# Down weights of the experts on 128 partitions, their last 48 rows in block-diagonal products

## Chip, cores and metric

The kernel runs on one core of one Trainium2 chip. The metric is the device time of one execution in microseconds (us); the times given are the median, the lowest and the highest of several runs. One more execution was recorded by the hardware profiler, and all rows below are from it.

## Reference

x has 2 x 1024 tokens of 256 features. The computation is a macaron block:

```python
x = x + 0.5 * ffn(layernorm(x))
x = x + attention(layernorm(x))
x = x + 0.5 * ffn(layernorm(x))

# ffn: 64 experts, top 6 for each token, 32 slots for each expert, plus a shared expert
buf = tokens of each expert                       # [64, 32 (+1), 256]
g = einsum("ech,ehi->eci", buf, w_gate)           # 256 -> 176
u = einsum("ech,ehi->eci", buf, w_up)
y = einsum("eci,eih->ech", silu(g) * u, w_down)   # 176 -> 256
ffn = sum over a token's slots of weight * y  +  silu(h @ sw_gate) * (h @ sw_up) @ sw_down
```

The attention is a segmented linear attention with 16 heads (delta update, causal in segments of 64); the change does not touch it. All numbers are float32.

## The kernel before

The function `ffn(f, acc)` is called for f = 0 and f = 1, with the attention between the two calls. Each call holds one block with a hand-written order of instructions for each engine: SP issues the loads, GpSimd (POOL) the gathers and scatters, TensorE (PE), ScalarE (ACT) and VectorE (DVE) compute, and semaphores join them.

A call first normalises x, computes the router's logits and the top 6, and builds for each expert a list of up to 32 tokens; beside it runs most of the shared expert. Then the expert stage takes the 64 experts in 16 groups (NG) of four (GE): four experts with 32 slots (CAP) fill 128 rows. For each group c:

- `load_group` (SP) loads gate, up and down weights into a ring of six buffers (RING). The first four sets have memory of their own; sets 4 and 5 lie in memory of the routing stage (`route`, `xw`), so that the groups that use them first can load only when that is done. From group 6 on, the load of group g waits for `down_psum` (its buffer is free, line 275) and until the gate and up weights of group g-1 have landed (line 253), and its down weights wait until those of g-1 have (line 260).
- the gather (POOL, line 303) brings the group's 128 token rows; `tokensT` and `copy_tokens` transpose them.
- `gate_up` multiplies with tiles of 32 columns of the array, one for each expert; `gate_silu` (ACT) and `hidden` (DVE) make the hidden rows `hid`, 128 slots x 176.
- `hiddenT` transposes the hidden rows and `copy_hidden` copies them to `hT`. The 176 features don't fit on 128 partitions. They are cut into features 0 to 95 and features 80 to 175, two pieces of 96 (HI) that overlap by 16.
- `down` multiplies: for each piece and each of the four experts one matmul with a tile of 32 columns. The 16 overlapping rows of the second piece must count once, so rows 0 to 15 of the second half of every down buffer are set to zero: by DVE ahead of its first work for sets 0 to 3 (line 540), and after routing for sets 4 and 5 (lines 641 and 643). PE waits for all six with `spare_zero`.
- `outputs` (DVE) weighs the rows, `dedup` (PE) sums those of the same token in the group, `copy_sum` (ACT) copies them, and a scatter (POOL, line 324) adds them to the result in DRAM. Each scatter waits for the one before. The gather of group g+4 is issued ahead of the scatter of group g.

In the second call, after scatter 12 (ADD_AT), two more transfers add a part of the shared expert's result, and POOL waits for them.

Of the kernel before, what the change touches and what calls it, by code (L numbers as in the profile page):

```python
# [13 lines left out]
ALU = mybir.AluOpType  # L14
# [3 lines left out]
P = 128  # L18
B, S, D = 2, 1024, 256
# [7 lines left out]
E, TOPK, FI, CAP = 64, 6, 176, 32  # L27
SI = 2 * FI
EPS = 1e-5
GE = P // CAP  # L30
NG = E // GE
RING = 6
# [1 line left out]
EARLY = 8  # L34
LATE_AT = 1
ADD_AT = 12
HI = 96
HO = FI - HI
ROW = D + E
EP = E + 2  # L40
BLK = 4 * P
# [10 lines left out]
def macaron_kernel(nc, x_in, Wq, Wk, Wv, Wo, betas, gate_w, w_gate, w_up, w_down, sw_gate, sw_up, sw_down,  # L52
                   c_mats, c_small, c_key, out):
    top = ExitStack()
    with top:
        def sem(name):
            return top.enter_context(nc.semaphore(name))

        def sb(scope, name, shape, dt=F32):
            return scope.enter_context(nc.sbuf_tensor(name, shape, dt))  # L60
# [12 lines left out]
        ident, causal, lower = mats[:, 0, :], mats[:, 1, :], mats[:, 2, :]  # L73
        small = sb(top, "small", [P, GE + 1])
        own_expert, spare_row = small[:, 0:GE], small[:, GE:GE + 1]
# [6 lines left out]
        bank = [psum[:, i, :] for i in range(8)]  # L82
# [65 lines left out]
        table_done, tok_stored, tok_loaded, row_loaded = (sem(n) for n in ("table_done", "tok_stored", "tok_loaded", "row_loaded"))  # L148
# [4 lines left out]
        sh_psum, sh_silu, sh_hid, sh_down, sh_sum = (sem(n) for n in (  # L153
            "sh_psum", "sh_silu", "sh_hid", "sh_down", "sh_sum"))
        acc_init, zero_row, zero_done = sem("acc_init"), sem("zero_row"), sem("zero_done")
        spare_zero, acc_added = sem("spare_zero"), sem("acc_added")
        w_loaded = [sem(f"w_loaded{i}") for i in range(RING)]
        wd_loaded = [sem(f"wd_loaded{i}") for i in range(RING)]
        gu_psum, ex_silu, ex_hid, hT_psum, hT_ready, down_psum, y_ready, same_ready, dedup_psum, sum_ready, scattered = (sem(n) for n in (
# [3 lines left out]
        def ffn(f, acc):  # L163
            with ExitStack() as scope:
# [37 lines left out]
                shh = [sb(scope, f"shh{f}{i}", [P, 3, BLK]) for i in range(2)]  # L202
                wg = [sb(scope, f"wg{f}{i}", [P, GE, KC, FI]) for i in range(RING - 2)]
                wu = [sb(scope, f"wu{f}{i}", [P, GE, KC, FI]) for i in range(RING - 2)]
                wd = [sb(scope, f"wd{f}{i}", [HI, GE, 2, D]) for i in range(RING - 2)]
                NW = GE * KC * FI
                for spare in (route, xw_flat):
                    wg.append(spare[:, 0:NW].rearrange("p (e k i) -> p e k i", e=GE, k=KC))
                    wu.append(spare[:, NW:2 * NW].rearrange("p (e k i) -> p e k i", e=GE, k=KC))
                    wd.append(spare[0:HI, 2 * NW:2 * NW + 2 * GE * D].rearrange("p (e j d) -> p e j d", e=GE, j=2))  # L210
                eg = [sb(scope, f"eg{f}{i}", [P, FI]) for i in range(2)]
                hid = [sb(scope, f"hid{f}{i}", [P, FI]) for i in range(2)]
                hT = [sb(scope, f"hT{f}{i}", [HI, 2, P]) for i in range(2)]
                zrow = tok_row[0:1, 0:ROW]
                block = scope.enter_context(nc.Block())
                g0 = f * NG
                HALF = NT // 2

                def w_count(g):
                    per = sum(1 for k in range(NG) if k % RING == g % RING)  # L220
                    return 32 * (f * per + g // RING + 1)

                def xg_count(g):
                    return 16 * (f * (NG // XR) + g // XR + 1)
# [10 lines left out]
                def _(sp):  # L235
# [15 lines left out]
                    def load_group(g, r):  # L251
                        if g >= RING:
                            sp.wait_ge(w_loaded[(g - 1) % RING], w_count(g - 1))
                        nc.sync.dma_start(wg[r][:, :, :, :], w_gate[bass.ds(g * GE, GE), :, :].rearrange(
                            "e (p k) i -> p e k i", k=KC)).then_inc(w_loaded[r], 16)
                        nc.sync.dma_start(wu[r][:, :, :, :], w_up[bass.ds(g * GE, GE), :, :].rearrange(
                            "e (p k) i -> p e k i", k=KC)).then_inc(w_loaded[r], 16)
                        if g >= RING:
                            sp.wait_ge(wd_loaded[(g - 1) % RING], w_count(g - 1))
                        nc.sync.dma_start(wd[r][:, :, 0, :], w_down[bass.ds(g * GE, GE), 0:HI, :].rearrange(  # L260
                            "e p d -> p e d")).then_inc(wd_loaded[r], 16)
                        nc.sync.dma_start(wd[r][HI - HO:HI, :, 1, :], w_down[bass.ds(g * GE, GE), HI:FI, :].rearrange(
                            "e p d -> p e d")).then_inc(wd_loaded[r], 16)

                    for g in range(NG):
                        if g == RING - 2:
# [70 lines left out]
                def _(pe):  # L337
# [9 lines left out]
                    for t in range(NT):  # L347
                        pe.wait_ge(xnT_ready, f * NT + t // 2 + 1)
                        for k in range(KC):
                            mm = nc.tensor.matmul(bank[2 + t // HALF][:, (t % HALF) * E:(t % HALF + 1) * E],  # L350
                                                  xnT[:, k, t * P:(t + 1) * P], gateT[:, k, :],
                                                  start=(k == 0), stop=(k == KC - 1))
# [79 lines left out]
                    def hiddenT(c):  # L432

                        pe.wait_ge(ex_hid, g0 + c + 1)
                        for j in range(2):
                            mm = nc.tensor.transpose(bank[7][0:HI, j * P:(j + 1) * P], hid[c % 2][:, j * HO:j * HO + HI], ident)
                        mm.then_inc(hT_psum, 1)

                    def down(c):
                        pe.wait_ge(hT_ready, g0 + c + 1)  # L440
                        if c:
                            pe.wait_ge(y_ready, g0 + c)
                        pe.wait_ge(wd_loaded[c % RING], w_count(c))
                        for j in range(2):
                            for e in range(GE):
                                mm = nc.tensor.matmul(bank[4][e * CAP:(e + 1) * CAP, 0:D],  # L446
                                                      hT[c % 2][:, j, e * CAP:(e + 1) * CAP],
                                                      wd[c % RING][:, e, j, :],
                                                      start=(j == 0), stop=(j == 1), tile_position=(0, e * CAP))
                        mm.then_inc(down_psum, 1)  # L450

                    def dedup(c):

# [5 lines left out]
                    pe.wait_ge(key_ready, 2 * (f + 1))  # L459
                    pe.wait_ge(sh_sum, 8 * f + 4)  # L460
                    pe.wait_ge(sh_hid, 12 * f + EARLY)
                    pe.wait_ge(spare_zero, RING * (f + 1))
                    tokensT(0)
                    tokensT(1)
                    gate_up(0)
# [17 lines left out]
                def _(act):  # L483
# [25 lines left out]

                    def copy_hidden(c):  # L510
                        act.wait_ge(hT_psum, g0 + c + 1)
                        nc.scalar.copy(hT[c % 2][:, :, :], bank[7][0:HI, 0:2 * P].rearrange("p (j t) -> p j t", j=2)).then_inc(hT_ready, 1)

                    def copy_sum(c):
                        act.wait_ge(dedup_psum, g0 + c + 1)
# [20 lines left out]

                @block.vector
                def _(dve):
                    for r in range(RING - 2):
                        nc.vector.memset(wd[r][0:HI - HO, :, 1, :], 0.0).then_inc(spare_zero, 1)  # L540
                    nc.vector.memset(ep[:, :, E:EP], -1.0).then_inc(sentinel, 1)
                    ln_vector(dve, 2 * f, xw, 1 if f == 0 else None)
                    def shared(u):
# [94 lines left out]
                    dve.wait_ge(mask_psum, 2 * (f + 1))  # L638
                    dve.wait_ge(key_ready, 2 * (f + 1))
                    dve.wait_ge(gw_ready, f + 1)  # L640
                    nc.vector.memset(wd[RING - 2][0:HI - HO, :, 1, :], 0.0).then_inc(spare_zero, 1)
                    dve.wait_ge(table_done, 16 * (f + 1))
                    nc.vector.memset(wd[RING - 1][0:HI - HO, :, 1, :], 0.0).then_inc(spare_zero, 1)

                    def destinations(n):

# [25 lines left out]
                    def hidden(c):  # L672
                        dve.wait_ge(ex_silu, g0 + c + 1)
                        nc.vector.tensor_tensor(hid[c % 2][:, :], eg[c % 2][:, :], bank[2][:, FI:2 * FI],  # L674
                                                ALU.mult).then_inc(ex_hid, 1)

                    def weigh(c):

# [778 lines left out]
```

## Time and profile before

| | us |
|---|---|
| median of 3 runs | 1343.91 |
| lowest and highest | 1342.62, 1353.76 |
| profiled execution, its own time | 1345.2 |
| its span, first to last instruction | 1343.3 |

| engine | busy us | share of the span |
|---|---|---|
| PE, matmuls | 1135.2 | 85% |
| PE, weight loads | 917.9 | 68% |
| DVE | 793.3 | 59% |
| ACT | 573.1 | 43% |
| POOL | 490.1 | 36% |

The shares are means over stages of different kinds. The page's mean DMA rate over the whole span is 88 GB/s, over the two expert stages (some 110 us each) it is three times that. The first block lasts to about 210 us, the attention from there to about 1130 us, and the second block to the end.

### The profile page before, as it was taken

To read this page: it belongs to the slowest core of one execution; us is meant where nothing else is said; L and a number is where in the kernel's file an instruction comes from. 1 tells how busy PE (TensorE), PEld (TensorE's weight loads), DVE (VectorE), ACT (ScalarE), POOL (GpSimd) and SP (SyncE) were. 2 spreads that over 40 slices of the span, in tenths; PEclk is the share of its full clock that TensorE was granted. 3 is DMA by queue.
4 is the path that set the end of the run, shared out by engine and by line. 5 is a ranking of instruction groups with operands and counts; after the bars stand their busy time and mean duration, and the time that the engine had idled before them with its cause. 6 is when DMAs were issued, how large, how long until landed. Compare 5 with 4: busy or idle time off the path is not lost. (4 is left out here: it accounts for less than half of the span.)

```text
span 1343.3 us, 25585 instructions
## 1 busy us (share of the span) xinstructions
PE 1135.2 (85%) x9364; PEld 917.9 (68%) x9364; DVE 793.3 (59%) x2320; ACT 573.1 (43%) x1560; POOL 490.1 (36%) x656
## 2 busy tenths in 40 slices
PE   5978651569999999999999999999999972987862
PEld 4535431448888888888888888888888852654541
DVE  6743115447777776777777777777777634753310
ACT  3111111435655556555556565555565521312110
POOL 0122330124535445445444454454544520013332
PEclk9988775889999999999999999999999997898976
DMA  9799945000000000000000000000000105979983
GB/s 301 233 279 273 277 99 172 22 16 2 17 4 18 21 1 22 21 1 21 21 1 21 21 1 21 21 1 21 21 1 6 52 16 170 263 222 290 287 218 51
DMA packets 101035, 118.50 MB, mean 88 GB/s; under 512 B 5664, under 2 KB 96816, under 8 KB 100656
## 3 DMA queue, kind: packets, MB, share of 16 engines
q1 hardware_dynamic: 91024, 94.81, 25.3%
q0 software_dynamic: 9888, 22.06, 6.4%
q8 instruction: 76, 1.25, 0.4%
q14 instruction: 47, 0.39, 0.1%
HBM read 98.99 MB, written 17.86 MB: 87 GB/s over the span
## 5 line engine op out<-in xcount | busy, mean ns | idle before, releaser
L861 POOL TENSOR_TENSOR addend<-vraw,nb_head 64x512 f32<-64x512 f32 x128 | 163.6, 1278 | 206.8 <-ACT vraw L1159 201.7
L1173 ACT COPY mem<-bank 128x258 f32<-128x258 f32 x240 | 90.0, 375 | 303.6 <-PE bank L1034 283.1
L1024 PE MATMUL bank<-mem,sg_kq 128*128 128x129 f32 x1024 | 165.8, 284 | 6.3 <-ACT mem L1173 6.3
L1338 DVE SCALAR_TENSOR_TENSOR outs<-bank,rden,addend 128x128 f32<-128x128 f32 x512 | 156.5, 347 | 9.8 <-DVE rden L1333 0.8
L1034 PE MATMUL bank<-outs,pad 128*128 128x129 f32 x960 | 153.6, 282 | 8.4 <-DVE outs L1338 8.3
L887 POOL COPY outs<-outs 64x256 f32<-64x256 f32 x128 | 50.3, 393 | 295.9 <-DVE outs L1338 294.5
L1034 PEld LDWEIGHTS bank<-outs,pad 128*128 128x128 f32 x960 | 134.6, 190 | 27.5 <-issue 11.2
L1024 PEld LDWEIGHTS bank<-mem,sg_kq 128*128 128x128 f32 x1024 | 137.9, 191 | 16.0 <-ACT mem L1173 9.9
L961 PE MATMUL bank<-wv,xnT 128*128 128x128 f32 x1024 | 144.5, 275 | 3.2 <-DVE addend L1321 3.2
L879 POOL TENSOR_TENSOR pad<-neg_sk,own_half 128x256 f32<-128x256 f32 x240 | 142.0, 609 | 4.7
L1055 PE MATMUL bank<-wo,x_sb 128*128 128x256 f32 x512 | 138.0, 380 | 1.3 <-ACT x_sb L1181 1.3
L961 PEld LDWEIGHTS bank<-wv,xnT 128*128 128x128 f32 x1024 | 132.1, 191 | 6.3 <-DVE addend L1321 4.1
L1321 DVE TENSOR_TENSOR addend<-bank,rr 64x256 f32<-64x256 f32 x256 | 107.4, 420 | 45.7 <-PE bank L1006 41.6
L941 PE MATMUL bank<-xnT_hi,wqk_hi 128*128 128x512 f32 x256 | 114.6, 447 | 11.6 <-DVE xnT_lo L1393 7.9
L941 PE MATMUL bank<-xnT_lo,wqk_hi 128*128 128x512 f32 x256 | 102.9, 402 | 0.0
L941 PE MATMUL bank<-xnT_hi,wqk_lo 128*128 128x512 f32 x256 | 102.9, 402 | 0.0
L1333 DVE RECIPROCAL rden<-bank 128x2 f32<-128x2 f32 x256 | 43.7, 171 | 87.4 <-PE bank L1024 78.5
L1151 ACT ACTIVATE prob<-qraw,sh 128x64 f32<-128x64 f32 x256 | 85.9, 336 | 11.9 <-DVE sh L1301 5.2
L1055 PEld LDWEIGHTS bank<-wo,x_sb 128*128 128x128 f32 x512 | 84.2, 190 | 6.2 <-issue 1.5
L674 DVE TENSOR_TENSOR hid<-eg,bank 128x176 f32<-128x176 f32 x32 | 10.8, 338 | 119.9 <-ACT eg L508 119.9
L1181 ACT COPY x_sb<-bank 128x256 f32<-128x256 f32 x128 | 77.9, 610 | 0.6 <-PE bank L1046 0.6
L1262 DVE TENSOR_SCALAR prob<-bank 128x512 f32<-128x512 f32 x64 | 44.3, 692 | 47.5 <-PE bank L941 47.4
(171 smaller groups left out, 2052.4 us busy)
## 6 DMA issues: line engine op xcount, KB each, us to landing
wg<-in_w_gate SPq DMA_DIRECT2D x24, 704.0 KB, 6.1
wu<-in_w_up SPq DMA_DIRECT2D x24, 704.0 KB, 9.1
wd<-in_w_down SPq DMA_DIRECT2D x24, 384.0 KB, 7.5
wd<-in_w_down SPq DMA_DIRECT2D x24, 320.0 KB, 9.5
dispatch_table<-xw POOLq DMA_DIRECT2D x2, 2560.0 KB, 12.5
out_x<-x_sb POOLq DMA_DIRECT2D x6, 512.0 KB, 7.8
route<-in_w_gate SPq DMA_DIRECT2D x4, 704.0 KB, 5.3
route<-in_w_up SPq DMA_DIRECT2D x4, 704.0 KB, 8.0
```

Of the source, the lines that this page charges most:

```text
L861: nc.gpsimd.tensor_tensor(addend[r][rows, t0:t0 + 4, half, :], vraw[rows, :, :], nb_head[r][rows, :].unsqueeze(1).broadcast_to([SEG, 4, DV ...
L879: nc.gpsimd.tensor_tensor(pad[s % PADS][:, :, :], neg_sk[r][:, s // 2:NT:NT // 2, :], own_half[:, s % 2:s % 2 + 1].unsqueeze(2).broadcast_ ...
L941: mm = nc.tensor.matmul(out, a[r][:, w, k, :], b[:, k, cols], start=(n == 0), stop=(n == 3 * KC - 1))
L961: mm = nc.tensor.matmul(bank[2][:, t * P:(t + 1) * P], xnT[:, k, tt:tt + P], wv[r][:, k, :], start=(k == 0), stop=(k == KC - 1))
L1024: mm = nc.tensor.matmul(bank[3][:, b * BM:b * BM + MV], sg_kq[r][:, b * (NT // 2) + s // 2, (s % 2) * P:(s % 2 + 1) * P], state[:, b, :], ...
L1034: mm = nc.tensor.matmul(bank[4][:, b * BM:b * BM + MV], pad[s % PADS][:, b, :], outs[s % 4][:, b, :], start=(s == 0 and b == 0), stop=True ...
L1055: mm = nc.tensor.matmul(bank[7][:, 0:D], attT[r][:, c * P:(c + 1) * P], wo[:, c, :], start=(c == 0), stop=(c == ROWG - 1))
L1151: nc.scalar.activation(segs(prob)[:, t, :], segs(smask)[:, t, :], ACT.Exp, bias=sh[:, t:t + 1], scale=SCALE, accum_out=rs[:, t:t + 1]).the ...
L1173: nc.scalar.copy(mem[:, :, :], bank[4][:, :].rearrange("p (b c) -> p b c", c=BM)[:, :, 0:MV]).then_inc(mem_ready, 1)
L1181: nc.scalar.copy(dst[:, :, :, u, :, :], src[:, :, :, 1 - u, :].rearrange("p b m (n c) -> p b m n c", c=ROWG)).then_inc(attT_ready, 1)
L1321: nc.vector.tensor_tensor(addend[r][other, t0 + m:t0 + 4:2, g, :], bank[2 + 4 * g][rows, 0:2 * P].rearrange("p (j c) -> p j c", c=P), rr[r ...
L1338: nc.vector.scalar_tensor_tensor(outs[s % 4][:, b, 0:DV], rd[:, b, 0:DV], rden[:, b:b + 1], addend[r][:, b * (NT // 2) + s // 2, s % 2, :] ...
```

## The change

The down weights of a group are loaded as a bulk and two tails. The bulk is rows 0 to 127 of the 176 of each of the four experts, to 128 partitions. The tails are the last 48 rows (FT): rows 128 to 159 of the four experts (TA = 32) stacked on 128 partitions, and rows 160 to 175 (TB = 16) stacked on 64. No row is loaded twice and no zeros are kept, so the memsets and their semaphore go.

For the tails to be multiplied for all four experts at once, the hidden rows of a slot must stand only in the place of its own expert. DVE builds such a matrix `tail`, 128 slots x 192: for each expert the last 48 features times 2 times `own_expert`, which is 0.5 for the expert of the slot and 0 otherwise. PE transposes features 0 to 127 of `hid` and the two parts of `tail`, so `hT` has three pieces, and the down product is four matmuls with tiles of 32 columns (features 0 to 127) and two full ones that add the tails.

```diff
-                wd = [sb(scope, f"wd{f}{i}", [HI, GE, 2, D]) for i in range(RING - 2)]
+                wd = [sb(scope, f"wd{f}{i}", [P, GE + 2, D]) for i in range(RING - 2)]
...
+                tail = [sb(scope, f"tail{f}{i}", [P, GE * FT]) for i in range(2)]
+                hT = [sb(scope, f"hT{f}{i}", [P, 3, P]) for i in range(2)]
...
-                            sp.wait_ge(wd_loaded[(g - 1) % RING], w_count(g - 1))
-                        nc.sync.dma_start(wd[r][:, :, 0, :], w_down[bass.ds(g * GE, GE), 0:HI, :].rearrange(
-                            "e p d -> p e d")).then_inc(wd_loaded[r], 16)
-                        nc.sync.dma_start(wd[r][HI - HO:HI, :, 1, :], w_down[bass.ds(g * GE, GE), HI:FI, :].rearrange(
-                            "e p d -> p e d")).then_inc(wd_loaded[r], 16)
+                            sp.wait_ge(wd_loaded[(g - 1) % RING], wd_count(g - 1))
+                        experts = slice(g * GE, (g + 1) * GE)
+                        nc.sync.dma_start(wd[r][:, 0:GE, :], w_down[experts, 0:P, :].rearrange("e p d -> p e d")
+                                          ).then_inc(wd_loaded[r], 16)
+                        nc.sync.dma_start(wd[r][:, GE, :], w_down[experts, P:P + TA, :]
+                                          ).then_inc(wd_loaded[r], 16)
+                        nc.sync.dma_start(wd[r][0:GE * TB, GE + 1, :], w_down[experts, P + TA:FI, :]
+                                          ).then_inc(wd_loaded[r], 16)
...
                         pe.wait_ge(ex_hid, g0 + c + 1)
-                        for j in range(2):
-                            mm = nc.tensor.transpose(bank[7][0:HI, j * P:(j + 1) * P], hid[c % 2][:, j * HO:j * HO + HI], ident)
-                        mm.then_inc(hT_psum, 1)
+                        nc.tensor.transpose(bank[7][:, 0:P], hid[c % 2][:, 0:P], ident)
+                        pe.wait_ge(tail_ready, g0 + c + 1)
+                        tails = tail[c % 2][:, :]
+                        nc.tensor.transpose(bank[7][:, P:2 * P], tails[:, 0:P], ident)
+                        nc.tensor.transpose(bank[7][0:GE * TB, 2 * P:3 * P], tails[:, P:GE * FT], ident).then_inc(hT_psum, 1)
...
-                        for j in range(2):
-                            for e in range(GE):
-                                mm = nc.tensor.matmul(bank[4][e * CAP:(e + 1) * CAP, 0:D],
-                                                      hT[c % 2][:, j, e * CAP:(e + 1) * CAP],
-                                                      wd[c % RING][:, e, j, :],
-                                                      start=(j == 0), stop=(j == 1), tile_position=(0, e * CAP))
-                        mm.then_inc(down_psum, 1)
+                        for e in range(GE):
+                            nc.tensor.matmul(bank[4][e * CAP:(e + 1) * CAP, 0:D],
+                                             hT[c % 2][:, 0, e * CAP:(e + 1) * CAP],
+                                             wd[c % RING][:, e, :],
+                                             start=True, stop=False, tile_position=(0, e * CAP), skip_group_check=True)
+                        nc.tensor.matmul(bank[4][:, 0:D], hT[c % 2][:, 1, :], wd[c % RING][:, GE, :],
+                                         start=False, stop=False, skip_group_check=True)
+                        nc.tensor.matmul(bank[4][:, 0:D], hT[c % 2][0:GE * TB, 2, :], wd[c % RING][0:GE * TB, GE + 1, :],
+                                         start=False, stop=True, skip_group_check=True).then_inc(down_psum, 1)
...
-                    pe.wait_ge(spare_zero, RING * (f + 1))
...
-                        nc.scalar.copy(hT[c % 2][:, :, :], bank[7][0:HI, 0:2 * P].rearrange("p (j t) -> p j t", j=2)).then_inc(hT_ready, 1)
+                        nc.scalar.copy(hT[c % 2][:, :, :], bank[7][:, 0:3 * P].rearrange("p (j t) -> p j t", j=3)).then_inc(hT_ready, 1)
...
-                    for r in range(RING - 2):
-                        nc.vector.memset(wd[r][0:HI - HO, :, 1, :], 0.0).then_inc(spare_zero, 1)
...
-                    nc.vector.memset(wd[RING - 2][0:HI - HO, :, 1, :], 0.0).then_inc(spare_zero, 1)
-                    dve.wait_ge(table_done, 16 * (f + 1))
-                    nc.vector.memset(wd[RING - 1][0:HI - HO, :, 1, :], 0.0).then_inc(spare_zero, 1)
...
+                        dve.wait_ge(ex_hid, g0 + c + 1)
+                        for i0, n, o in ((P, TA, 0), (P + TA, TB, GE * TA)):
+                            mm = nc.vector.scalar_tensor_tensor(
+                                tail[c % 2][:, o:o + GE * n].rearrange("p (e i) -> p e i", e=GE),
+                                hid[c % 2][:, i0:i0 + n].unsqueeze(1).broadcast_to([P, GE, n]), 2.0,
+                                own_expert.unsqueeze(2).broadcast_to([P, GE, n]), ALU.mult, ALU.mult)
+                        mm.then_inc(tail_ready, 1)
```

## Rows read from the trace of the kernel before

**Rows 1.** The page, the span in 40 slices: busy tenths of the DMA engines.

```profile
DMA  9799945000000000000000000000000105979983
```

**Rows 2.** Windows, both expert stages: busy by engine, PEclk, DMA share, GB/s.

```profile
75.00:178.00 103.00, 77.50 (x740) 46.16 (x732) 31.73 (x137) 18.42 (x53) 28.43 (x23) 0.85 1.03 272
1205.00:1303.00 98.00, 73.85 (x730) 45.45 (x730) 31.10 (x137) 18.00 (x52) 28.53 (x23) 0.90 1.04 283
```

**Rows 3.** Waits of SP's queue, second stage: us in total, times, longest.

```profile
SPq L253 <- DMA wu<-in_w_up: 36.3, 7, 6.3
SPq L260 <- DMA wd<-in_w_down: 13.0, 7, 2.2
...
SPq L272 <- DMA xg<-dispatch_table,src_i: 6.4, 1, 6.4
```

**Rows 4.** Timeline of SP, second block: start us, us, gate loads of single groups.

```profile
1145.77 1.64 SPq L254 DMA_DIRECT2D wg<-in_w_gate  x1
...
1152.83 2.73 SPq L254 DMA_DIRECT2D wg<-in_w_gate  x1
...
1192.41 0.39 SPq L254 DMA_DIRECT2D route<-in_w_gate  x1
...
1221.28 0.39 SPq L254 DMA_DIRECT2D wg<-in_w_gate  x1
...
1290.52 0.39 SPq L254 DMA_DIRECT2D wg<-in_w_gate  x1
```

**Rows 5.** Windows of one microsecond, second block; the last two columns are DMA.

```profile
1123.00:1124.00 1.00, 0.00 (x0) 0.00 (x0) 0.00 (x0) 0.00 (x0) 0.00 (x0) 0.50 1.09 384
...
1142.00:1143.00 1.00, 0.00 (x0) 0.00 (x0) 0.86 (x5) 0.00 (x0) 0.00 (x0) 0.50 1.06 368
...
1146.00:1147.00 1.00, 1.00 (x7) 0.81 (x5) 1.00 (x5) 0.57 (x2) 0.00 (x0) 0.50 1.14 223
...
1153.00:1154.00 1.00, 1.00 (x11) 1.00 (x11) 0.00 (x0) 0.00 (x0) 0.00 (x0) 1.00 1.19 239
...
1231.00:1232.00 1.00, 1.00 (x20) 0.71 (x16) 0.00 (x0) 0.00 (x0) 0.82 (x1) 0.50 0.94 226
```

**Rows 6.** Chain that ended last, second block: start us, us, what.

```profile
1130.64 0.91 DVE wd L540
...
1134.81 5.20 DVE ln_st L99 x16
...
1194.15 7.16 DMA xg<-dispatch_table,src_i
...
1305.57 1.52 PE bank L446 x16
```

**Rows 7.** Timeline of POOL, second stage: scatters 0, 10, 11, 12 and the last gather.

```profile
1220.92 1.69 POOL L324 DMA_INDIRECT out_x<-keys,dst_i  x1 [9.24 <-DMA out_x<-x_sb]
...
1303.09 1.59 POOL L324 DMA_INDIRECT out_x<-keys,dst_i  x1 [5.62 <-DMA out_x<-keys,dst_i]
1304.98 0.99 POOL L303 DMA_INDIRECT xg<-dispatch_table,src_i  x1 [0.30 <-issue]
1308.40 1.59 POOL L324 DMA_INDIRECT out_x<-keys,dst_i  x1 [2.44 <-ACT keys L518]
1313.01 1.57 POOL L324 DMA_INDIRECT out_x<-keys,dst_i  x1 [3.01 <-DMA out_x<-keys,dst_i]
```

**Rows 8.** Timeline of DVE, start of the first block.

```profile
6.76 1.41 DVE L99 BATCH_NORM_STATS2 ln_st<-x_sb 128x6 f32<-128x256 f32 x4 [0.28 <-DMA x_sb<-in_x]
```

**Rows 9.** Groups by line, 1200 to 1343 us: busy us, mean ns, idle before.

```profile
L377 PE MATMUL bank<-swd,shh 128*128 128x256 f32 (+1 forms) x48 | 11.0, 379 | 0.0
...
L512 ACT COPY hT<-bank 96x256 f32<-96x256 f32 x16 | 5.9, 371 | 2.8 <-PE bank L436 2.8
...
L674 DVE TENSOR_TENSOR hid<-eg,bank 128x176 f32<-128x176 f32 x16 | 5.4, 338 | 57.2 <-ACT eg L508 57.2
...
L688 DVE TENSOR_SCALAR keys<-tok_row,tok_col 128x128 f32<-128x128 f32 x16 | 4.4, 278 | 0.0
```

More of the change, by code:

```diff
@@ L36 @@
 ADD_AT = 12
-HI = 96
-HO = FI - HI
+FT = FI - P
+TA = 32
+TB = FT - TA
 ROW = D + E
@@ L155, in macaron_kernel @@
         acc_init, zero_row, zero_done = sem("acc_init"), sem("zero_row"), sem("zero_done")
-        spare_zero, acc_added = sem("spare_zero"), sem("acc_added")
+        tail_ready, acc_added = sem("tail_ready"), sem("acc_added")
         w_loaded = [sem(f"w_loaded{i}") for i in range(RING)]
@@ L209, in ffn @@
                     wu.append(spare[:, NW:2 * NW].rearrange("p (e k i) -> p e k i", e=GE, k=KC))
-                    wd.append(spare[0:HI, 2 * NW:2 * NW + 2 * GE * D].rearrange("p (e j d) -> p e j d", e=GE, j=2))
+                    wd.append(spare[:, 2 * NW:2 * NW + (GE + 2) * D].rearrange("p (e d) -> p e d", d=D))
                 eg = [sb(scope, f"eg{f}{i}", [P, FI]) for i in range(2)]
                 hid = [sb(scope, f"hid{f}{i}", [P, FI]) for i in range(2)]
-                hT = [sb(scope, f"hT{f}{i}", [HI, 2, P]) for i in range(2)]
+                tail = [sb(scope, f"tail{f}{i}", [P, GE * FT]) for i in range(2)]
+                hT = [sb(scope, f"hT{f}{i}", [P, 3, P]) for i in range(2)]
                 zrow = tok_row[0:1, 0:ROW]
@@ L221, in w_count, with wd_count @@
                     return 32 * (f * per + g // RING + 1)
+                def wd_count(g):
+                    return w_count(g) // 32 * 48
                 def xg_count(g):
@@ L442, in down @@
                             pe.wait_ge(y_ready, g0 + c)
-                        pe.wait_ge(wd_loaded[c % RING], w_count(c))
-                        for j in range(2):
-                            for e in range(GE):
-                                mm = nc.tensor.matmul(bank[4][e * CAP:(e + 1) * CAP, 0:D],
-                                                      hT[c % 2][:, j, e * CAP:(e + 1) * CAP],
-                                                      wd[c % RING][:, e, j, :],
-                                                      start=(j == 0), stop=(j == 1), tile_position=(0, e * CAP))
-                        mm.then_inc(down_psum, 1)
+                        pe.wait_ge(wd_loaded[c % RING], wd_count(c))
+                        for e in range(GE):
[7 more added lines that the diff above has]
+                                         start=False, stop=True, skip_group_check=True).then_inc(down_psum, 1)
                     def dedup(c):
```

## The prediction

> **What bounds the kernel now.** I read the page first: its slices show the DMA engines full at both ends of the span and idle in the middle [rows 1]. The middle is attention, which the change does not touch; the ends are the two feed-forward blocks. The windows over the two expert stages give 103 and 98 us in which the mean DMA share is 1.03 and 1.04, while PE is busy for 77.5 and 73.9 us, DVE for a third and ACT for a fifth [rows 2]. So the stage is a transfer stage. The waits of the DMA-issuing SP queue say the same from the other side: in the second stage the large ones are for the weights of the group before to land (lines 253 and 260), and none is at line 275, for a free buffer [rows 3]. From the first to the last gate load of the steady stretch (groups 7 to 15) SP needs 69.2 us, 8.66 us a group [rows 4].
>
> Then the single-microsecond windows, for what a group's transfers do. Gate and up weights stream at 363 to 370 GB/s, the down weights at 223 to 239 [rows 5]; 1408 KB at 368 and 704 KB at 230 make 3.9 + 3.1 = 7.0 us, which is the spacing of the gate loads where nothing else runs (7.06 us) [rows 4]. Rows of the same 1 KB written to all 128 partitions (x for the second block) went at 384 GB/s [rows 5]. So the down transfers, to 96 and 80 partitions, are the slow part.
>
> Last the chain of waits and GpSimd's timeline. The end of the second block is not set by the weights but by the 16 scatters, each of which waits for the one before [rows 6, 7]. They come 8.2 us apart while weights load (82.2 us for 10) and 4.6 us when nothing loads [rows 7]. The weights are some groups ahead: the load of group 15 is issued at 1290.5, its gather only at 1305.0 [rows 4, 7]. A later end of the loads therefore does not move the end one for one.
>
> **The change part by part.**
>
> **Memsets of line 540.** They are on the chain of the second block: four of 0.91 us with 0.16 us between them, and the layer norm starts at 1134.8 instead of 1130.6 [rows 6]. What follows is compute up to the gathers, so 4.3 us go, all of it. In the first block the next thing late is x: statistics on its second part wait until 6.76 us for the load [rows 8], so nothing goes. The two later memsets (lines 641, 643) go too, with PE's wait for `spare_zero`; PE then waits for the gather, which landed at 1201.3 [rows 6]. Nothing.
>
> **Bulk of the down weights.** 512 KB to 128 partitions with both sides led by the partition, like the gate weights: 0.524 MB at 368 GB/s = 1.4 us.
>
> **The two tails, 128 + 64 KB.** Every weight transfer of the kernel before is led on both sides by 80, 96 or 128 rows. Each tail is led in DRAM by 4 experts (their rows are not adjacent) and in SBUF by 128 or 64 partitions. I take it that each is split by the count of 4 and so runs on four of the 16 engines, the same four for both; no row shows such a transfer, so I bound it. Each engine gets 48 KB (49.2 kB). One engine's share of the fast rows is 368/16 = 23 GB/s, of the slow ones 223/16 = 14 GB/s [rows 5]: 2.1 to 3.5 us. These four engines then need 1.4 + 2.1 to 3.5 = 3.5 to 4.9 us for a group's down weights where all 16 need 3.1 us now: +0.4 to +1.8 us. SP issues the next group only when the last engine is done, so the slowest engines set the pace. I take +1.5, near the slow end, because the slow row is the one with writes to fewer than 128 partitions, and a tail's four engines are at any moment on still fewer.
> What the pages say of this stands apart. The Trainium skill, "DMA: Bandwidth & Descriptors", section "Why a DMA increments its semaphore by 16 and not by 1", has a transfer use the largest count of engines up to 16 that divides the slowest dimension of both sides: 4 here, against 16 for 80, 96 and 128 rows. By that rule the sum is the one made here; without it, the second rival below. The Trainium skill, "SBUF — State Buffer", section "Door 1: The DMA port swizzle", lets bandwidth follow the ports that the partitions reach, and partitions 32 apart share one; the trace agrees for 96 and 80 rows (223 to 239 GB/s). By it two of the four engines would meet on the same port, and the tails would take the 3.5 us; with +1.8 in place of +1.5 the sum below ends at +26 us.
>
> Groups 0 to 3 load during routing, and the next gate load comes 39.6 us after that of group 3 [rows 4], where a group takes 7: the up to 7 us that four groups add are hidden. The other 12 groups of each block count: 24 x 1.5 = 36 us (24 x 0.4 = 10 to 24 x 1.8 = 43). SP issues one DMA more a group, some 0.4 us [rows 4]; behind it stands only a load that waits for landings anyway.
>
> **How much of that reaches the end.** If the scatters keep their 8.2 us, each microsecond that the loads last longer replaces unloaded scatters by loaded ones: 1 - 4.6/8.2 = 0.44 us. If they stretch with the groups, because their packets stand behind a longer queue on those four engines, it is 1. I take 0.7: 36 x 0.7 = 25 us (4 to 43 at the ends).
>
> **Compute of a group.** DVE: two more operations; one of 128x128 from SBUF takes 0.28 us [rows 9], together with the half-size second one about 0.5. PE: three transposes for two (+0.2); the down product takes 1.52 us for 16 passes now, 95 ns each, and a full-width pass of 256 columns 11.0/48 = 229 ns: 8 x 95 + 4 x 229 = 1.68, +0.16 [rows 6, 9]. ACT: 384 columns in the place of 256, whose copy takes 371 ns [rows 9], at most half more, +0.1 to +0.2. In all 1.0 us a group; the bounds are 0.7 (the operations half as dear) and 1.4 (each as dear as the costliest like it). It lies under the waits: DVE idles 57 us of the second stage before `hid` [rows 9], and the chain of the stage holds none of these steps between scatters. PE's new wait for `tail_ready` stands ahead of the late shared pieces and the next group's token transposes, which wait for gathers. I cost it at nothing; uncovered it would be 32 x 1.0 = 32 us.
>
> **Sum.** Span 1343.3, profiled execution 1345.2: +25 - 4.3 = +21, so 1366. The median of the runs, 1343.9, is 1.3 below the profiled execution: 1365.
>
> **The rivals.**
> First, the longer loads stay covered: tails at the fast rate and scatters at their old spacing. 24 x 0.4 x 0.44 - 4.3 = 0: 1344. For it: the lead of the weights at the end [rows 4, 7]. Against: the scatters' own spacing doubles under load [rows 7], so they feel the queue.
> Second, the other side: the tails use all 16 engines. All 704 KB then go at the fast rate, 2.0 us for 3.1, at most 24 x 1.1 x 0.44 = 12 us besides the memsets, 1328. But SP asks for the next group only when the one before has landed, and where the down weights end now the queue already thins (0.94 busy at 226 GB/s) [rows 3, 5]; most of the saving becomes idle queue. With a third of it: 1344 - 4 - 4 = 1336. It decides as soon as one tail lands no later than a bulk transfer. For it speaks that 80 and 96 rows used every engine (shares over 1.1) [rows 5]; against, that a count of 4 has nothing there to be split by 16.
> Third, the added second of compute per group becomes the bound: 1344 - 4 + 32 = 1372. Against it the idle times above.
>
> **How the numbers follow.** Forecast 0.65 (1352 to 1385 within it), first rival 0.17, second 0.13, third 0.05. The range 1334 to 1385 takes in the first rival, most of the second and the bounds of the forecast up to a transfer of 1 for the whole +1.8. Within 1% (13.4 us, about what a measurement of this kernel tells from no change) lie 1330.5 to 1357.3. Faster: a quarter of the second rival and a little from the memsets, 0.05. Within: the rest of that rival, the first, and the low quarter of the forecast, 0.32. Slower: 0.63.
>
> **What would show it.** Right: in the stages the DMA share falls clearly below 1 (12 engines wait for four) while the rate falls under 272 and 283 GB/s; SP's gate loads come about 10 us apart; its waits at line 260 grow beyond 13 us; the scatters under load are 9 us or more apart; lines 540 to 643 are gone and layer norm starts at once. Wrong: gate loads 8.7 us apart or less and a tail that lands with the bulk (second rival), or PE and DVE waiting for `tail` ahead of the scatters (third). What would upset all: a scatter spacing that falls although the loads last longer.

## The result and the profile after

The changed kernel takes 1335.48 us (median of nine runs, 1333.8 to 1339.9), the kernel before 1345.38 in the same measurement (nine runs, 1342.62 to 1353.76). The ratio is 0.9923, interval 0.9903 to 0.9943: about 10 us faster. A second series gave 0.9916 [0.9888, 0.9943] (label e0_again). The forecast was +21 us: the time moved the other way. The span of the profiled execution is 1333.4 us (1343.3 before).

I cut the two spans at the same events. "Scatter spacing" is the mean over scatters 0 to 8 of a stage, "gate load spacing" the mean over groups 7 to 15, each for the first and the second block, in us, from the start times in the two timelines. Attention starts with DVE's copy to `seg_mask`, the second block with SP's load of the router weights (`gate_sb`).

| | before | after |
|---|---|---|
| scatter spacing, blocks 1 / 2 | 8.54 / 8.13 | 7.88 / 7.79 |
| gate load spacing, blocks 1 / 2 | 8.97 / 8.66 | 9.00 / 9.14 |
| block 1, from the gate load of group 4 to attention | 147.4 | 141.4 |
| attention | 919.3 | 923.0 |
| block 2, its start to the gate load of group 4 | 62.1 | 57.5 |
| block 2, from there to scatter 15 | 143.2 | 140.4 |

So 6.0 us come from the first expert stage, 4.6 from ahead of the gathers of the second block, 2.8 from its expert stage, and attention gives 3.7 back. The second profile of the same kernel (e0_again) has 59.6 us in the place of 57.5, so one profile fixes the 4.6 to some 2 us.

The views that answer to the rows of before, first the chain of waits of the kernel after: the layer norm's statistics of the second block are the first thing on it, at 1128.14 instead of 1134.81 after four memsets [rows 6].

```profile
1128.14 5.23 DVE ln_st L100 x16
```

The two expert stages as windows (busy time of PE, PEld, DVE, ACT and POOL, granted clock, DMA share, GB/s). The share is 0.89 where it was 1.03 and 1.04 [rows 2], at nearly the same rate as before in the first block (273 for 272 GB/s) and 270 for 283 in the second: part of the engines idle, and the others pass more bytes in their busy time.

```profile
75.00:178.00 103.00, 87.98 (x745) 52.61 (x742) 39.07 (x170) 21.04 (x55) 31.10 (x25) 0.92 0.89 273
1200.00:1300.00 100.00, 85.47 (x761) 51.60 (x753) 38.56 (x167) 21.34 (x56) 32.67 (x26) 0.96 0.89 270
```

Single microseconds of the second block of after. The first is gate and up rows. In the second nearly all packets are of 1 KB, the bulk of a group's down rows: 347 GB/s where the old down loads had 223 to 239 [rows 5]. In the third tails run beside the next gate loads, and all of it comes to 247. In the last, in the steady stretch, SP has issued the next gate load only just before, and what runs is nearly a tail by itself: 86 GB/s at a share of 0.29, which is the time of 4.6 engines, 19 GB/s each.

```profile
1140.00:1141.00 1.00, 1.00 (x6) 0.71 (x5) 1.00 (x5) 0.73 (x2) 0.00 (x0) 0.50 1.06 366
...
1142.00:1143.00 1.00, 1.00 (x7) 0.72 (x5) 0.00 (x0) 0.73 (x2) 0.00 (x0) 0.60 1.09 347
...
1144.00:1145.00 1.00, 1.00 (x12) 1.00 (x10) 0.00 (x0) 0.89 (x2) 0.00 (x0) 1.00 1.09 247
...
1231.00:1232.00 1.00, 1.00 (x30) 0.87 (x33) 0.56 (x1) 0.67 (x2) 0.79 (x1) 1.00 0.29 86
```

Waits of SP's queue in the second stage of after (total us, times, longest). The old 36.3 + 13.0 = 49.3 us [rows 3] are 22.8 + 21.3 = 44.1: the wait has moved from the gate and up weights to the down weights, as forecast, but SP does not wait longer in all.

```profile
SPq L266 <- DMA wd<-in_w_down: 22.8, 7, 4.0
SPq L258 <- DMA wu<-in_w_up: 21.3, 7, 3.4
```

POOL's timeline in the second stage of after, scatters 0, 8, 10, 11 and 15; in brackets the idle time ahead and who ended it. Scatters 0 to 10 take 76.75 us for 82.2 before [rows 7]. After scatter 10 the order turns: 35.65 us for the last five, 32.5 before. In after SP issues the last tail at 1290.2 us, together with scatter 10; in before its last load went out at 1294.0, 9 us ahead of that scatter.

```profile
1213.41 1.68 POOL L332 DMA_INDIRECT out_x<-keys,dst_i  x1 [7.78 <-DMA out_x<-x_sb]
...
1275.70 1.59 POOL L332 DMA_INDIRECT out_x<-keys,dst_i  x1 [5.02 <-DMA out_x<-keys,dst_i]
...
1290.16 1.59 POOL L332 DMA_INDIRECT out_x<-keys,dst_i  x1 [3.78 <-DMA out_x<-keys,dst_i]
...
1298.36 1.59 POOL L332 DMA_INDIRECT out_x<-keys,dst_i  x1 [5.31 <-DMA out_x<-keys,dst_i]
...
1325.81 1.56 POOL L332 DMA_INDIRECT out_x<-keys,dst_i  x1 [3.05 <-DMA out_x<-keys,dst_i]
```

Groups by line of after, 1200 us to the end: the added or grown operations. `tail` costs 2 x 255 ns a group, the copy of `hT` 478 ns where it took 371 [rows 9], and DVE still idles 42 us ahead of `hid` (57 before).

```profile
L523 ACT COPY hT<-bank 128x384 f32<-128x384 f32 x15 | 7.2, 478 | 2.6 <-PE bank L447 2.6
L684 DVE SCALAR_TENSOR_TENSOR tail<-hid,small 128x128 f32<-128x128 f32 (+1 forms) x30 | 6.4, 255 | 0.5
...
L680 DVE TENSOR_TENSOR hid<-eg,bank 128x176 f32<-128x176 f32 x15 | 5.1, 337 | 42.2 <-ACT eg L519 42.2
```

### The profile page after: what moved, and what is told of

It is laid out like the page before. It is cut to its first block and busy times, and to the rows that moved or that the text cites. A ratio compares the mean times of both kernels' runs of the same rounds, so it can differ in the third digit from the quotient of the medians.

```text
span 1333.4 us, 25479 instructions
## 1 busy us (share of the span) xinstructions
PE 1159.6 (87%) x9268; PEld 932.7 (70%) x9268; DVE 798.0 (60%) x2372; ACT 578.3 (43%) x1560; POOL 490.1 (37%) x656
```

## The experiments

Three series, each beside its own runs of the kernel before (medians 1348.06, 1347.38 and 1346.64 us); ratios are against those. In the expectations, Q is the theory that a scatter stands behind the weight packets queued in front of it, so that its spacing follows how much is queued; W is that the end follows the time at which the weights have all landed. What each run gave, in the terms of the table above:

| run | ratio to before | scatter spacing 1 / 2 | gate spacing 1 / 2 |
|---|---|---|---|
| e0_again (the change) | 0.9916 | 7.74 / 7.66 | 9.00 / 9.06 |
| e1_sixteen | 0.9864 | 7.67 / 7.86 | 8.19 / 7.86 |
| e5_tails_once | 0.9796 | 7.73 / 7.07 | 7.56 / 7.41 |
| e6_two | 1.0190 | 7.86 / 7.73 | 11.60 / 11.70 |
| e2_memset_late | 0.9967 | 8.67 / 7.96 | 9.35 / 8.79 |
| e4_double | 0.9883 | 7.77 / 7.88 | 9.25 / 9.15 |
| e7_128_48 | 0.9837 | 7.74 / 7.66 | 7.91 / 8.32 |
| e8_bulk96 | 0.9899 | 8.36 / 8.15 | 8.50 / 8.84 |
| e3_deeper | 0.9807 | 7.28 / 7.59 | 7.97 / 7.90 |
| e7_again | 0.9882 | 8.07 / 8.14 | 8.28 / 8.14 |
| e9_shallow7 | 0.9967 | 7.71 / 7.51 | 10.63 / 10.46 |
| e10_shallow1 | 0.9926 | 6.96 / 7.59 | 10.13 / 9.56 |

### First series: what do the tails cost?

**e0_again**: the changed kernel as it is.

> The changed kernel once more, for how much a second profile of it differs: scatters under load 7.6 to 7.9 us apart, gate loads 8.9 to 9.2, attention (start of the second block less end of the first) 919 to 923 us, 1333 to 1338 us.

1337.41 us, 0.9916 [0.9888, 0.9943]. The result holds in a second series, and so do both spacings, to 0.14 us.

**e1_sixteen**: the tails' rows are written with row ahead of expert, so that both sides of each tail are led by 32 or 16 rows, and DVE builds the tail matrix in the same order.

```
-nc.sync.dma_start(wd[r][:, GE, :], w_down[experts, P:P + TA, :]
+nc.sync.dma_start(wd[r][:, GE, :], w_down[experts, P:P + TA, :].rearrange("e p d -> p e d")
...
-    tail[...].rearrange("p (e i) -> p e i", e=GE), hid[...].unsqueeze(1)..., own_expert.unsqueeze(2)...
+    tail[...].rearrange("p (i e) -> p i e", e=GE), hid[...].unsqueeze(2)..., own_expert.unsqueeze(1)...
```

> The tails are laid out with the row ahead of the expert (partition 4*row + expert), so that both sides of their transfers lead with 128/32 and 64/16 and can be split over 16 engines; the tail matrix is built in the same order. Theory Q (queue): scatters come closer together because the down rows now go to all 128 partitions at full packet rate, so the queue that a scatter's packets stand behind is shorter; the four-engine tails cost some 0.5 us a group. It expects packets under 512 B at 6176 (5408 with four engines), gate loads 8.6 us apart or less (9.0 and 9.1 in the changed kernel), scatters under load 7.7 us apart or less, and a time of 1322 to 1331 us. Rival I (idle engines): scatters come closer because 12 engines are free while four carry the tails. It expects scatters 8.2 to 8.6 us apart again and 1337 to 1345 us.

1328.84 us, 0.9864 [0.9822, 0.9906]. That the tails of the change run on four engines, and these on sixteen, is inferred from the page's count of small packets. Its line of e1:

```profile
DMA packets 101548, 118.50 MB, mean 89 GB/s; under 512 B 6176, under 2 KB 97328, under 8 KB 101168
```

and of after:

```profile
DMA packets 100780, 118.50 MB, mean 89 GB/s; under 512 B 5408, under 2 KB 96560, under 8 KB 100400
```

Against e0_again of the same series e1 is 0.5% faster, some 7 us (the intervals just overlap), and its gate loads are 0.8 and 1.2 us closer. That is the price of the four engines. The DMA share of the stage comes back with it (0.99 over the row below, 0.92 in the change over the same 70 us), and the scatter spacing stays within 0.2 us of e0_again, where rival I wanted 8.2 us or more: twelve idle engines are not what lets the scatters through. Windows over part of the second stage of e1:

```profile
1200.00:1270.00 70.00, 64.87 (x537) 39.48 (x537) 31.93 (x139) 15.51 (x41) 23.18 (x19) 0.98 0.99 317
```

**e5_tails_once**: leaves out the tail loads of all groups but the first six of each block, so that later groups multiply stale tails.

```
 nc.sync.dma_start(wd[r][:, 0:GE, :], ...)
+if g >= RING:
+    return
 nc.sync.dma_start(wd[r][:, GE, :], ...)
```

> The tails are loaded for the first six groups of a block alone, and later groups multiply with old ones: 192 KB less for each of ten groups. It shows what the four-engine tails cost in all. Theory Q expects gate loads 8.3 us apart or less, scatters 7.3 us apart or less, and 1318 to 1328 us. Rival I expects scatters 8.2 us or more apart, since nothing keeps 12 engines free, and 1335 us or more.

1318.78 us, 0.9796 [0.9753, 0.984]. Without the tails the gate loads are 1.44 and 1.65 us closer than in e0_again of its series, and 18.6 us go. Ten groups of each block load no tails, so 10 x (1.44 + 1.65) = 31 us of loads give 0.6 of it back. The scatters come 7.73 and 7.07 us apart, where Q wanted 7.3 or less: a miss in the first block.

**e6_two**: each tail as two transfers that are led by 2 experts.

```
+for h in range(2):
+    pair = slice(g * GE + 2 * h, g * GE + 2 * h + 2)
+    nc.sync.dma_start(wd[r][2 * TA * h:2 * TA * (h + 1), GE, :], w_down[pair, P:P + TA, :]
...
```

> Each tail is loaded as two transfers led by 2 experts, so that two engines carry what four carried: a dose twice as large. Theory Q expects some 2.4 us more for the down weights of a group on these two engines (48 more packets of 1 KB at some 50 ns), gate loads 11 us or more apart, scatters 9 us or more apart and 1355 to 1385 us. Rival I expects 14 engines free for longer and scatters 7.7 us apart or less, at most 1345 us.

1371.35 us, 1.019 [1.0148, 1.0233]. The gate loads come 2.6 us further apart than in the change. If the doubled load of each engine in use costs one more tail's time, a group's tails on four engines take about 2.6 us. The scatters, which Q wanted at 9 us or more, stay at 7.7 to 7.9 until the weights themselves become late. POOL's timeline of e6, second stage, scatters 0, 8 and 11: from scatter 9 to 12 POOL waits for `keys`, the product of the group, no longer for the scatter before.

```profile
1231.09 1.68 POOL L336 DMA_INDIRECT out_x<-keys,dst_i  x1 [7.37 <-DMA out_x<-x_sb]
...
1292.92 1.59 POOL L336 DMA_INDIRECT out_x<-keys,dst_i  x1 [4.86 <-DMA out_x<-keys,dst_i]
...
1324.53 1.59 POOL L336 DMA_INDIRECT out_x<-keys,dst_i  x1 [10.17 <-ACT keys L533]
```

### Second series: what brings the scatters closer?

**e2_memset_late**: the kernel before, with the four memsets of line 540 behind the layer norm.

```
-for r in range(RING - 2):
-    nc.vector.memset(wd[r][0:HI - HO, :, 1, :], 0.0).then_inc(spare_zero, 1)
 ln_vector(dve, 2 * f, xw, 1 if f == 0 else None)
+for r in range(RING - 2):
+    nc.vector.memset(...)
```

> The kernel before, its four memsets of line 540 moved behind the layer norm on DVE, where DVE waits for PE. If they cost 4.3 us on the path of the second block, the time is 4.3 us shorter, 1339 to 1342 us, and the second block reaches its first ring-4 load 57 to 58 us after its start (62.0 before). Rival: what follows them waits for something else, and less than 1 us goes.

1344.31 us, 0.9967 [0.9939, 0.9995], which is 4.4 us of 1347.38 (0.7 to 8.2). In the profile the second block reaches the gate load of group 4 after 57.7 us instead of 62.1, from the load at line 244 to the one at line 254 (SP's timeline of e2):

```profile
1135.98 0.52 SPq L244 DMA_DIRECT2D gate_sb<-in_gate_w  x1
...
1193.65 0.38 SPq L254 DMA_DIRECT2D route<-in_w_gate  x1
```

So the profile shows the 4.3 us that were forecast for the memsets, and the times agree within a wide interval. The rest of the gain is not theirs: the scatters of e2 are no closer than before (8.67 and 7.96 us).

**e4_double**: DVE's two `tail` operations twice, once into a spare buffer.

```
-for i0, n, o in ((P, TA, 0), (P + TA, TB, GE * TA)):
+for to, i0, n, o in ((to, *x) for to in (spare_tail, tail) for x in (...)):
```

> The changed kernel, with the two operations that build the tail matrix issued twice (once into a spare tile): some 0.5 us more on DVE for each of 32 groups. If the added compute is covered, the time is that of the changed kernel within 3 us (1333 to 1338). If it lies on the path, 16 us more.

1336.33 us, 0.9883 [0.9831, 0.9935], no slower than the change, where 16 us more were to be expected if it lay on the path. DVE's part of the added compute is covered.

**e7_128_48**: the kernel before with the first piece of 128 rows and the second of 48 rows, at partitions 0 to 47, each led by its rows; no memsets, no zeros, no block-diagonal product.

```
-HI = 96
+HI = 128
...
-nc.sync.dma_start(wd[r][HI - HO:HI, :, 1, :], ...
+nc.sync.dma_start(wd[r][0:HO, :, 1, :], ...
...
-    hT[c % 2][:, j, e * CAP:(e + 1) * CAP], wd[c % RING][:, e, j, :],
+    hT[c % 2][0:(HI, HO)[j], j, e * CAP:(e + 1) * CAP], wd[c % RING][0:(HI, HO)[j], e, j, :],
...
```

> The load form alone, without block-diagonal products: features 0 to 127 and 128 to 175 as the two pieces of the kernel before, the second on 48 partitions for each expert, loaded by 16 engines; no memsets, no tail matrix. Theory Q expects most of the gain: scatters 7.6 to 8.1 us apart, since 512 of 704 KB go at the full rate and 192 KB to 48 partitions go slower, and 1328 to 1338 us. Rival F (the block-diagonal product is what gains) expects scatters 8.2 us or more apart and 1338 to 1345 us.

1326.75 us, 0.9837 [0.9778, 0.9895]. As fast as e1 without any of the change's compute, and beyond e2, which has only the memsets out of the way (the intervals don't meet): the gain is in how the rows are loaded, not in the product of four experts' last rows, and the compute of that product does not show in the time.

**e8_bulk96**: e1, with the bulk load cut at partition 96. Bytes, product and order stay; each group has one transfer more.

```
-nc.sync.dma_start(wd[r][:, 0:GE, :], w_down[experts, 0:P, :].rearrange("e p d -> p e d")
+for lo, hi in ((0, 96), (96, P)):
+    nc.sync.dma_start(wd[r][lo:hi, 0:GE, :], w_down[experts, lo:hi, :].rearrange("e p d -> p e d")
```

> The kernel with the 16-engine tails, but the bulk of the down weights is issued as two transfers, to partitions 0 to 95 and 96 to 127. Bytes, places in memory, engines and compute are the same; only the set of partitions that one transfer reaches is changed. Theory Q (a transfer to 96 partitions moves its rows slower, and the scatters stand behind that) expects the down rows under 260 GB/s again in part, scatters under load 8.0 to 8.6 us apart (7.65 and 7.69 without the cut) and 1334 to 1342 us. Rival F (the shorter spacing is from another part of the change) expects 7.6 to 7.8 us and 1326 to 1332 us.

1337.96 us, 0.9899 [0.9847, 0.9951]; e1, in the series before, had 0.9864, and the two intervals overlap. The trace is clearer. Two microseconds of e8's second block in which such a load passes: the slow rate is back, at 1.13 to 1.15 busy (e1 moves 341 GB/s at 1.04 from 1145 to 1146 us).

```profile
1144.00:1145.00 1.00, 0.95 (x7) 0.98 (x8) 0.00 (x0) 0.66 (x2) 0.00 (x0) 1.00 1.15 221
1145.00:1146.00 1.00, 1.00 (x11) 1.00 (x11) 0.00 (x0) 0.98 (x3) 0.00 (x0) 1.00 1.13 200
```

With it the scatter spacing is back too, 8.36 and 8.15 (POOL's timeline of e8, scatters 0 and 8 of the second stage: 65.2 us for eight):

```profile
1217.68 1.69 POOL L333 DMA_INDIRECT out_x<-keys,dst_i  x1 [7.75 <-DMA out_x<-x_sb]
...
1282.87 1.59 POOL L333 DMA_INDIRECT out_x<-keys,dst_i  x1 [7.84 <-DMA out_x<-keys,dst_i]
```

### Third series: the length of the queue

**e3_deeper**: e1, where a group's gate load waits for the gate and up weights of the group two before.

```
-sp.wait_ge(w_loaded[(g - 1) % RING], w_count(g - 1))
+sp.wait_ge(w_loaded[(g - 2) % RING], w_count(g - 2))
```

> The kernel with the 16-engine tails; a group's gate and up loads wait for those two groups before in place of one, so the queue of weight transfers is longer, with the same packets. Theory Q expects scatters under load further apart, 8.2 us or more (7.65 and 7.69 with the shorter queue), although the weights land sooner (gate loads 7.5 us apart or less), and no gain: 1326 to 1338 us. Rival W (the end follows the weights) expects a gain of 5 us or more: 1316 to 1324 us.

1318.55 us, 0.9807 [0.9755, 0.9859]: by its median the fastest version with the whole computation, faster than both kernels. More is queued at any moment, and Q wanted the scatters at 8.2 us or more and no gain; they came 7.28 and 7.59 us apart, so that this part of Q falls. The gate loads came 7.97 and 7.90 us apart, not the 7.5 or less that it expected. W, which wanted a gain of 5 us or more, has it. POOL's timeline of e3, scatters 0, 8 and 15 of the second stage:

```profile
1204.32 1.69 POOL L332 DMA_INDIRECT out_x<-keys,dst_i  x1 [7.68 <-DMA out_x<-x_sb]
...
1265.02 1.59 POOL L332 DMA_INDIRECT out_x<-keys,dst_i  x1 [4.69 <-DMA out_x<-keys,dst_i]
...
1308.75 1.56 POOL L332 DMA_INDIRECT out_x<-keys,dst_i  x1 [2.90 <-DMA out_x<-keys,dst_i]
```

and the windows over its second stage, where the engines move 342 GB/s at a share of 1.06 (e1: 317 at 0.99):

```profile
1200.00:1270.00 70.00, 63.37 (x531) 38.52 (x530) 28.19 (x121) 14.71 (x38) 23.43 (x18) 0.95 1.06 342
```

**e9_shallow7** and **e10_shallow1**: e7 and e1 with one more wait ahead of the gate load, for all the down weights of the group before, so that less is queued.

```
 sp.wait_ge(w_loaded[(g - 1) % RING], w_count(g - 1))
+sp.wait_ge(wd_loaded[(g - 1) % RING], w_count(g - 1))
```

(in e10 the count is `wd_count(g - 1)`)

> The kernel with 128 + 48 rows and no block-diagonal product; a group's gate loads also wait until the down weights of the group before have landed, so the queue is shorter and runs empty between groups. Theory Q expects scatters under load 7.3 us apart or less (7.72 and 7.79 without the wait) although gate loads are 9 us or more apart, and 1316 to 1327 us, as long as the weights still come ahead of the gathers. Rival W expects 5 us or more lost: 1331 to 1345 us.

> The same added wait in the kernel with 16-engine tails and the block-diagonal product. Theory Q: scatters 7.3 us apart or less (7.65 and 7.69 without), 1318 to 1329 us. Rival W: 1333 to 1345 us.

1342.95 us, 0.9967 [0.9941, 0.9992], and 1336.97, 0.9926 [0.9899, 0.9952]: slower than e7_again (same series) and than e1 (another series, the intervals just overlap). Q expected a gain, W the loss. The scatters hardly come closer in three of the four stages (7.71, 7.51 and 7.59; 6.96 in the first block of e10), and the loads, 9.6 to 10.6 us apart, make the products late. Two scatters of e9's first block, whose long waits are for `keys` and not for a scatter:

```profile
182.74 1.58 POOL L325 DMA_INDIRECT ffn_sum<-keys,dst_i  x1 [8.05 <-ACT keys L517]
192.85 1.55 POOL L325 DMA_INDIRECT ffn_sum<-keys,dst_i  x1 [8.53 <-ACT keys L517]
```

**e7_again**: e7 in this series.

> The kernel with 128 + 48 rows once more, beside the one with the added wait: 1324 to 1332 us.

1328.37 us, 0.9882 [0.9831, 0.9934]; the first run's 0.9837 lies inside. Its scatters, at 8.07 and 8.14, are wider than in the first profile of the same kernel (7.74 and 7.66): one profile fixes a spacing to no better than 0.5 us here.

## Why the prediction was wrong, by its own steps

**Memsets, compute: right.** The stretch with the memsets lost 4.6 us in the profile (2.5 in e0_again), and they gave 4.4 by themselves (e2, 0.7 to 8.2); 4.3 were forecast. The added compute is hidden (e4; e7, which has none of it, is no faster than e1), as costed; third rival out. In the first block nothing went ahead of the gate load of group 4 (63.6 us in both profiles), as forecast. PE's new wait shows nowhere among the releasers of the scatters of after.

**Bulk and tails: the mechanism was right, the size was not.** The bulk runs at 347 GB/s, near the forecast 368. The tails do run on four engines, by the small packets and the share of 0.29 in a microsecond with little but tails. By the Trainium skill, "DMA: Bandwidth & Descriptors", section "Why a DMA increments its semaphore by 16 and not by 1", the count of 4 that leads them allows just that; the trace agrees, by the 768 packets that e1 adds. But my +1.5 holds 3.2 us for 192 KB of tails (1.4 + 3.2 against 3.1), near the slow bound of 3.5. By the rate of the microsecond at 1231, 196.6 kB at 86 GB/s, they take 2.3 us, and by e6's 2.6 us longer groups about 2.6: near the fast bound of 2.1. So the group's down weights need 1.5 (0.524 MB at 347 GB/s) + 2.3 to 2.6 us, +0.7 to +1.0 against 3.1; the gate loads came only 0.03 and 0.48 us further apart, 0.26 in the mean, for +1.5 forecast. My low bound, +0.4, was the better value. With it the forecast's share of 0.7 still gives a slower kernel than measured, 24 x 0.4 x 0.7 - 4.3 = +2.4 us, so the size of the tails is not all that was wrong.

By the Trainium skill, "SBUF — State Buffer", section "Door 1: The DMA port swizzle", partitions 32 apart can share a port, from which I had estimated that engines meet on one and the tails take the 3.5 us; the trace does not bear that out in the steady stretch. There the tails' 1 KB packets took 54 ns in the mean at 1231 us and 51 at 1232, and those of the bulk 51 at 1142. Only ahead of the gathers, beside gate loads, did they take 78 ns (247 GB/s in all at 1144 us), and there the gate packets slowed too, from 65 to 97 ns. I had also read the slow loads to 96 and 80 partitions as agreeing with that section. By its table both sets still reach all 16 ports, the even ones with more partitions than the odd ones, so an uneven load of the ports would fit their 223 to 239 GB/s, the number of ports would not; no run here tests which.

**How much of longer loads reaches the end: right at its low end, not at the 0.7 I took.** Between kernels of the first series 24 steady groups that are 2.6 us longer (e6 against e0_again: 63 us of loads) cost 34 us, 0.54; 1.0 us shorter (e1) 24 us of loads and 8.6 us, 0.36; e5 0.6. I had 0.44 to 1.

**The step that failed** is the assumption under that share: "If the scatters keep their 8.2 us" or stretch. They did neither; they came closer. I had even written that such a spacing would upset all, and gave it no chance. Scatters 0 to 10 took 7.4 and 5.4 us less in the two blocks (mean spacing 8.60 and 8.22 before, 7.85 and 7.67 after), and the five behind them 0.9 and 3.2 us more. In the terms of the forecast: while loads last 86 and 82 us, 86/7.85 - 86/8.60 = 0.96 and 82/7.67 - 82/8.22 = 0.72 more scatters are done, and each saves one of 4.6 us later: 4.4 + 3.3 = 7.7 us. Longer loads give back 24 x 0.26 x 0.44 = 2.7, the memsets give 4.3: 9.3 us in all. That this lies close to the 10 us measured is luck: the three stretches of the two blocks gave 6.0 + 4.6 + 2.8 = 13.4, and 3.7 of it went in attention, which no step of mine foresees. Some 4 us of the 13.4 are not in this sum.

Of the signs that I named, the share fell (0.89), the waits for the down weights grew (22.8 us for 13.0), and the memsets are gone. The gate loads came 9.0 and 9.1 us apart and not 10, the rate fell in the second stage alone (270 for 283 GB/s), and the scatters came 7.9 and 7.8 us apart instead of 9 or more.

Why they came closer is shown as far as this. With 96-partition loads (before, e2, e8) the spacing in the first block is 8.36 to 8.67 us, in seven profiles of the change and its variants, with the bulk to 128 partitions and the tails on two to sixteen engines or mostly left out (after, e0_again, e1, e3, e4, e5, e6), 7.28 to 7.88. In the second block it is 7.96 to 8.15 against 7.07 to 7.88.

The 1 KB packets of the loads say which sort a kernel is of: from 1205 to 1285 us one takes 76 ns in the mean in before and 69 in e8, 50 in after, 47 in e1 and 50 in e3 (means over the trace's 6,100 to 7,000 packet records of that size). e8 differs from e1 in the partitions that one transfer covers, and in one transfer more a group (e6 has two more and stays with the second sort); it lies with the first sort. The waits themselves say the same. Over scatters 1 to 8 of both blocks, those waits that POOL's timeline puts down to the scatter before are 5.4 us in the mean in before, 5.4 in e2 and 5.6 in e8, but 4.9 in after, 4.8 in e0_again, 4.9 in e1, 4.5 in e3, 5.0 in e4, 4.7 in e5 and 4.8 in e6 (11 to 16 waits of each profile). It isn't the idle engines (e1), nor is it the length of the queue (e3, e6, e9, e10), nor the granted clock (from 1200 to 1270 us 0.97 in e8 and in after). Nor is it the mean rate, 272 and 283 GB/s before and 273 and 270 after. What remains is that a scatter gets through sooner among packets that take 50 ns than among packets that take 76. That is argued from this sorting of profiles and from one reversal (e8); how the engines take turns between the two queues no run shows.

The e7 profiles, with 48 rows in a transfer of their own and packets of 56 and 53 ns, lie on both sides (7.66 to 8.14; waits 4.7 and 5.1 us) and don't settle whether a slow part of 192 KB is enough to widen it.

**Rivals.** The second rival's 1336 us is the measured time, but not its mechanism: it is the tails on sixteen engines, and that is e1, at 1328.84 us. Its low end, 1328, is met there by chance: it has the loads 1.1 us shorter and the scatters at their old spacing, and in e1 the gate loads came 0.8 us closer than before and the scatters came closer too. In the first rival the time was 1344, with scatters at their old spacing.

**What stays open.** Attention took 3.7 us longer in the profile of after. Over all profiles it lies between 917.6 and 924.6 us, in kernels that share its code, so I put no part of the result there. Windows near its end show the granted clock at 1.00 before,

```profile
1081.00:1091.00 10.00, 6.86 (x42) 5.17 (x41) 3.12 (x12) 2.10 (x6) 3.06 (x6) 1.00 0.00 0
```

and at 0.68 after, with PE busy for longer over no more matmuls:

```profile
1075.00:1085.00 10.00, 8.66 (x38) 6.46 (x37) 2.34 (x9) 1.63 (x5) 2.66 (x5) 0.68 0.00 0
```

No run tries what the cause is.

## What to carry to other kernels

Where a chain of small transfers sets the end beside a stream of loads, as 32 scatters do here, a new form of the loads can change how soon the small ones land, even at about the same mean rate (272 and 273 GB/s in the first stage; waits of 5.4 us before, 4.9 after): price that chain anew and don't carry its old spacing over. Look at which dimension leads both sides of a transfer: putting the rows ahead of the experts cost nothing and was worth some 7 us (e1; the intervals just overlap). And here, waiting for the group two before instead of the last one gave some 8 us more (e3 0.9807 against e1 0.9864, from two series whose intervals overlap).

## What the runs showed of the hardware that was not expected

- Rows of 1 KB to 128 partitions passed at 347 GB/s, where loads to 96 and 80 partitions fell to 223 to 239, with the engines busier (1.14 and 1.19 against 1.09). Cutting one load at partition 96 was enough (e8: 200 to 221 GB/s).
- Tails on four engines of sixteen ran at 19 GB/s for each engine in use, close to the 347/16 = 22 of the bulk: here few engines were slow in sum, and not each by itself.
- The scatters' spacing under load differed with the form of the loads and not measurably with how many were queued: with one group more queued (e3) 7.28 and 7.59 us, with less than in e7 (e9) 7.71 and 7.51.
